# Two loading queues, a reordered weight split and shifted warm-up matmuls in a two-layer transformer kernel

## The edit

The two token tiles are loaded through two queues, SyncE's and ScalarE's. Behind them ScalarE's queue carries the first pair's weights, SyncE's the identity and the second pair's weights, now in three parts with a semaphore each. The output weights, `rows` and `had` move back in SyncE's order. ScalarE's and GpSimd's programs split the third pair around the first softmax. There are 11 warm-up matmuls at the start in place of 14, and 2 more after the token transposes.

```diff
@@ -34,8 +34,8 @@
 C0 = I0 // P
 I1 = 1024
 C1 = I1 // P
-WARMING = 14
-WARM_LN2, WARM_LN3, WARM_LN4 = 1, 1, 2
+WARMING = 11
+WARM_LN1, WARM_LN2, WARM_LN3, WARM_LN4 = 2, 1, 1, 2
 
 W_PART = KC * 2 * DH
 QKV_SLOTS, WO_SLOTS = 3, 2
@@ -239,6 +239,7 @@
         loaded_x = [sem(f"loaded_x{t}") for t in range(NT)]
         loaded_ident = sem("loaded_ident")
         loaded_first = [sem(f"loaded_first{n}") for n in range(3)]
+        loaded_second = [sem(f"loaded_second{n}") for n in range(3)]
         loaded_qkv = [sem(f"loaded_qkv{n}") for n in range(QKV_SLOTS)]
         loaded_wo = [sem(f"loaded_wo{n}") for n in range(WO_SLOTS)]
         loaded_mask = sem("loaded_mask")
@@ -335,7 +336,7 @@
 
         def qkv_loaded(p):
 
-            return loaded_qkv[p % QKV_SLOTS], 16 * (p // QKV_SLOTS + (p % QKV_SLOTS != 0))
+            return loaded_qkv[p % QKV_SLOTS], 16 * (p // QKV_SLOTS + (p % QKV_SLOTS == 2))
 
         def wo_loaded(p):
             return loaded_wo[p % WO_SLOTS], 16 * (p // WO_SLOTS + 1)
@@ -344,23 +345,21 @@
 
         @block.sync
         def _(sp):
-            for t in range(NT):
-                sp.dma_start(xres[:, t, :], x_v[:, t, :]).then_inc(loaded_x[t], 16)
+            sp.dma_start(xres[:, 0, :], x_v[:, 0, :]).then_inc(loaded_x[0], 16)
             sp.dma_start(ident[:, :], mats_in[:, M_ID:M_ID + P]).then_inc(loaded_ident, 16)
             for n in range(3):
-                sp.dma_start(qkv_raw[:, 0, n, :], qkv_in[0, :, n * W_PART:(n + 1) * W_PART])\
-                    .then_inc(loaded_first[n], 16)
+                sp.dma_start(qkv_raw[:, 1, n, :], qkv_in[1, :, n * W_PART:(n + 1) * W_PART])\
+                    .then_inc(loaded_second[n], 16)
             sp.dma_start(mask_f[:, :], mats_in[:, M_MASK:M_MASK + 2 * P]).then_inc(loaded_mask, 16)
             sp.dma_start(vecs[:, :], vecs_in).then_inc(loaded_vecs, 16)
-            for p in (1, 2):
-                sp.dma_start(qkv_raw[:, p, :, :], qkv_in[p]).then_inc(loaded_qkv[p], 16)
-                sp.dma_start(wo_raw[:, p - 1, :], wo_in[p - 1]).then_inc(loaded_wo[p - 1], 16)
+            sp.dma_start(qkv_raw[:, 2, :, :], qkv_in[2]).then_inc(loaded_qkv[2], 16)
+            for p in range(WO_SLOTS):
+                sp.dma_start(wo_raw[:, p, :], wo_in[p]).then_inc(loaded_wo[p], 16)
             half = PAIRS // 2
             sp.dma_start(q8_raw[:, 0:half, :], q8_in[:, 0:half, :]).then_inc(loaded_q8[0], 16)
-            sp.dma_start(rows[:, :, :], rows_in).then_inc(loaded_rows, 16)
-            sp.dma_start(had[:, :], mats_in[:, M_H:M_H + P]).then_inc(loaded_had, 16)
             later = [(q8_raw[:, half:, :], q8_in[:, half:, :], loaded_q8[1]), (ug[:, :, :, :, :], ug_in, loaded_ug),
-                     (wd_a[:, :, :], wd_in, loaded_wd), (l1w[:, :, :, :], l1w_in, loaded_l1w)]
+                     (wd_a[:, :, :], wd_in, loaded_wd), (l1w[:, :, :, :], l1w_in, loaded_l1w),
+                     (rows[:, :, :], rows_in, loaded_rows)]
             for p in range(3, PAIRS):
 
                 sp.wait_ge(wqkv_split, 3 * (p - QKV_SLOTS) + 3)
@@ -370,6 +369,7 @@
                 if later:
                     dst, src, done = later.pop(0)
                     sp.dma_start(dst, src).then_inc(done, 16)
+            sp.dma_start(had[:, :], mats_in[:, M_H:M_H + P]).then_inc(loaded_had, 16)
             p = PAIRS - 1
             sp.wait_ge(wo_split, p - WO_SLOTS + 1)
             sp.dma_start(wo_raw[:, p % WO_SLOTS, :], wo_in[p]).then_inc(loaded_wo[p % WO_SLOTS], 16)
@@ -522,6 +522,7 @@
             keep_warm(bank_o, WARMING)
             pe.wait_ge(loaded_ident, 16)
             turn_tokens(0)
+            keep_warm(bank_o, WARM_LN1)
             for which in range(3):
                 proj_tile(0, which)
             scores(0, 0)
@@ -743,13 +744,13 @@
 
             def load_table(func):
 
-                nc.scalar.activation(table[:, :], ident[:, 0:1], func)
+                nc.scalar.activation(table[:, :], ones_b[:, 0:1], func)
 
             def w_hi(p, which):
                 if p >= PAIRS:
                     return
-                if p == 0:
-                    act.wait_ge(loaded_first[which], 16)
+                if p < 2:
+                    act.wait_ge((loaded_first, loaded_second)[p][which], 16)
                 else:
                     act.wait_ge(*qkv_loaded(p))
                 if p >= 2:
@@ -817,28 +818,32 @@
                 copy(z_hi[:, :, :], two(bank_z[:, :])).then_inc(zhi_done, 1)
 
 
-            act.wait_ge(loaded_ident, 16)
+            act.dma_start(xres[:, 1, :], x_v[:, 1, :]).then_inc(loaded_x[1], 16)
+            for n in range(3):
+                act.dma_start(qkv_raw[:, 0, n, :], qkv_in[0, :, n * W_PART:(n + 1) * W_PART])\
+                    .then_inc(loaded_first[n], 16)
+            act.wait_ge(ones_ready, 1)
             load_table(ACT.Exp)
             for which in range(3):
                 w_hi(0, which)
             ln_hi(0)
-            w_hi(1, 0)
             for which in range(3):
+                w_hi(1, which)
                 proj_part(0, which)
-                if which < 2:
-                    w_hi(1, which + 1)
+            w_hi(2, 0)
+            exps(0, 0)
+            exps(0, 1)
+            w_hi(2, 1)
+            proj_part(1, 0)
+            o_hi(0)
+            pt_part(0, 0)
+            proj_part(1, 1)
+            w_hi(2, 2)
+            pt_part(0, 1)
+            proj_part(1, 2)
             act.wait_ge(cam_arg, 1)
             nc.scalar.activation(cam[:, 1:2], cam[:, 0:1], ACT.Exp, scale=-1.0).then_inc(cam_exp, 1)
-            o_hi(0)
-            exps(0, 0)
-            exps(0, 1)
-            proj_part(1, 0)
-            pt_part(0, 0)
-            proj_part(1, 1)
-            w_hi(2, 0)
-            pt_part(0, 1)
-            proj_part(1, 2)
-            w_hi(2, 1)
+            o_hi(1)
             for p in range(1, PAIRS - 1):
                 exps(p, 0)
                 if p >= 2:
@@ -854,11 +859,8 @@
                 proj_part(p + 1, 0)
                 if 2 <= p <= 5:
                     fp8_magnitude()
-                w_hi(*((p + 2, 0) if p >= 2 else (2, 2)))
+                w_hi(p + 2, 0)
                 proj_part(p + 1, 1)
-                if p == 1:
-                    o_hi(1)
-                    w_hi(3, 0)
                 w_hi(p + 2, 1)
                 w_hi(p + 2, 2)
                 o_hi(p + 1)
@@ -1326,22 +1328,22 @@
             for p in range(2):
                 for which in range(3):
                     w_lo(p, which)
-            o_lo(0)
+            w_lo(2, 0)
             normalise(0, 0)
             normalise(0, 1)
-            w_lo(2, 0)
             w_lo(2, 1)
+            o_lo(0)
+            w_lo(2, 2)
+            o_lo(1)
             for p in range(1, PAIRS):
                 if p < PAIRS - 1:
                     normalise(p, 0)
                 if 2 <= p < PAIRS - 1:
                     o_lo(p)
                 normalise(p, 1)
-                if p <= 2:
-                    w_lo(p + 1, 2)
-                if p in (1, PAIRS - 1):
+                if p == PAIRS - 1:
                     o_lo(p)
-                for which in range(2 if p == 1 else 3):
+                for which in range(3):
                     w_lo(p + 2, which)
                 if p == PAIRS - 2:
```

## The computation

```python
x = x + attn(layernorm(x), W_K, W_Q, W_V, W_O)
# attn:
k = einsum('ihd,bpd->biph', W_K, x); q = ...W_Q...; v = ...W_V...
scores = einsum('biph,biqh->biqp', k, q)
attn = softmax((scores * mask - 1e10 * (1 - mask)) / sqrt(d_head))
z = einsum('biqp,biph->biqh', attn, v)
out = einsum('df,bqf->bqd', W_O, z_flat)
# then: quantised feed-forward, a second attention, a rotated feed-forward
...
```

## The kernel as it stood

| | |
|---|---|
| time, median of 3 runs | 138.25 us (138.01 to 138.39) |
| the profiled execution's own time | 137.92 us |
| its span on the slowest core (core 4) | 136.1 us |
| spans of the 8 cores | 133.6 to 136.1 us |
| TensorE matmul busy, share of the span | 125.6 us, 92% |
| ScalarE / VectorE / GpSimd busy | 88.9 / 91.2 / 80.8 us |
| mean granted TensorE clock of the cores | 0.985 to 1.000 |

### One profiled run, no edit

One profiled execution on the slowest core, in us unless ns is written; L12 is line 12 of the kernel. 1 busy time (PEld: TensorE's weight loads), 2 busy tenths in 40 slices (PEclk: granted clock), 3 DMA queues, 4 the chain that ended last, 5 costly groups with the idle time before them and its releaser, 6 DMA issues.

```text
span 136.1 us, 2617 instructions; the slowest of 8 cores (133.6 to 136.1 us)
## 1 busy us (share of the span) xinstructions
PE 125.6 (92%) x878; PEld 109.4 (80%) x878; DVE 91.2 (67%) x297; ACT 88.9 (65%) x242; POOL 80.8 (59%) x89
## 2 busy tenths in 40 slices
PE   5939499999999999999999989989999999899992
PEld 2429499989999999999999968739977976538990
DVE  2722565787778969789787585665749569595741
ACT  3152765899898898888967476575574433788540
POOL 0082972769898778496689983039960796007300
PEclk9999869999999999999999999999999999999999
DMA  3899999950799999950200000000000000000001
GB/s 101 171 269 323 353 284 368 335 194 8 246 284 270 323 306 342 336 217 5 77 2 2 0 0 5 0 0 0 0 5 0 0 0 0 0 0 0 7 0 39
DMA packets 4477, 16.57 MB, mean 122 GB/s; under 512 B 624, under 2 KB 1392, under 8 KB 3824
## 3 DMA queue, kind: packets, MB, share of 16 engines
q1 hardware_dynamic: 4464, 16.41, 38.4%
HBM read 16.28 MB, written 0.13 MB: 121 GB/s over the span
## 4 chain that ended last, share of the span: by engine, by line
PE 73%; DVE 8%; DMA 6%; ACT 4%; POOL 3%; SPq 2%; issue 2%; POOLq 0%; DVEq 0%
PE bank_pj L384 23%; PE bank_o L384 13%; DMA qkv_raw<-in_qkv 6%; PE bank_s L384 6%; PE bank_t L463 4%; PE bank_z L384 4%; PE bank_s L452 3%; PE bank_pj L585 3%; PE bank_pj L714 3%; PE bank_m L384 2%; POOL wqkv_lo L1291 2%; PE bank_z L479 2%; PE bank_z L714 2%; PE bank_m L714 1%; PE bank_pj L664 1%
## 5 line engine op out<-in xcount | busy, mean ns | idle before, releaser
L1291 POOL TENSOR_TENSOR wqkv_lo<-qkv_raw,wqkv_hi 128x512 fp32r<-128x512 f32 x24 | 30.4, 1289 | 16.7 <-ACT wqkv_hi L742 16.7
L384 PE MATMUL bank_pj<-xt_hi,wqkv_hi 128*128 128x256 f32 x64 | 19.0, 304 | 2.3 <-ACT xt_hi L742 2.3
L742 ACT ACTIVATE wqkv_hi<-qkv_raw 128x512 fp32r<-128x512 f32 x24 | 14.4, 624 | 6.6 <-DMA qkv_raw<-in_qkv 6.6
L796 ACT ACTIVATE prob<-prob,nbias 128x128 f32<-128x128 f32 (+1 forms) x32 | 14.2, 447 | 5.8 <-DVE nbias L1054 5.8
L384 PE MATMUL bank_pj<-xt_hi,wqkv_lo 128*128 128x256 f32 x64 | 17.9, 287 | 0.0
L384 PE MATMUL bank_pj<-xt_lo,wqkv_hi 128*128 128x256 f32 x64 | 17.9, 287 | 0.0
L1311 POOL TENSOR_SCALAR probn<-prob,rinv 128x128 f32<-128x128 f32 (+1 forms) x30 | 12.5, 428 | 6.8 <-DVE rinv L1062 6.6
L384 PEld LDWEIGHTS bank_pj<-xt_hi,wqkv_hi 128*128 128x128 f32 x64 | 12.4, 197 | 2.5 <-ACT wqkv_hi L742 2.5
L1054 DVE CUSTOM_DVE_ANT_0 prob<-bank_s,mask_f 128x128 f32<-128x128 f32 (+1 forms) x32 | 10.1, 356 | 6.2 <-PE bank_s L384 6.2
L384 PEld LDWEIGHTS bank_pj<-xt_lo,wqkv_hi 128*128 128x128 f32 x64 | 12.4, 196 | 0.0
L384 PEld LDWEIGHTS bank_pj<-xt_hi,wqkv_lo 128*128 128x128 f32 x64 | 12.2, 194 | 0.0
(11 more groups left out here) (269 smaller groups left out, 413.4 us busy)
## 6 DMA issues: line engine op xcount, KB each, us to landing
qkv_raw<-in_qkv SPq DMA_DIRECT2D x7, 768.0 KB, 13.6
q_raw<-in_q SPq DMA_DIRECT2D x2, 1152.0 KB, 12.3
wo_raw<-in_wo SPq DMA_DIRECT2D x8, 256.0 KB, 7.6
ug<-in_ug SPq DMA_DIRECT2D x1, 2048.0 KB, 12.0
l1w<-in_l1w SPq DMA_DIRECT2D x1, 1280.0 KB, 12.7
wd_a<-in_wd SPq DMA_DIRECT2D x1, 1024.0 KB, 13.7
qkv_raw<-in_qkv SPq DMA_DIRECT2D x3, 256.0 KB, 5.0
rows<-in_rows SPq DMA_DIRECT2D x1, 512.0 KB, 14.1
```

The source lines that it names most:

```text
L384: mm = nc.tensor.matmul(dst, lhs, rhs, start=start and n == 0, stop=stop and n == len(pairs) - 1)
L742: return nc.scalar.activation(dst, src, ACT.Copy, **kw)
L796: a = nc.scalar.activation(prob[:, u % 2, cs], prob[:, u % 2, cs], ACT.Exp, bias=nbias[:, u, qt:qt + 1], scale=-1.0, accum_out=rsum[:, u, ...
L1291: return nc.gpsimd.tensor_tensor(dst, src, f32(hi), ALU.subtract)
```

## A guess before measuring

TensorE was taken to bound almost the whole kernel, so time follows when its unbroken work begins. On the slowest core -1.7 us, with 0.7 given back for a possible clock fall, left about 1.0 us of gain: 137.2 us, range 135.7 to 139.0.

## Measured

Slower: a run takes 1.8% more time than it did.

| | before | after |
|---|---|---|
| time, median | 138.32 us (138.01 to 138.51, 4 runs) | 140.34 us (140.04 to 140.40, 4 runs) |
| ratio, 95% interval | | 1.0176 (1.0127 to 1.0224) |
| the profiled execution's own time and its slowest span | 137.92 and 136.1 us | 140.40 and 138.6 us |

The medians lie 2.0 us apart; the ratio stands for some 2.4 us, its interval for 1.8 to 3.1.

What follows compares the result with a forecast made beforehand.

Steps and rivals of the forecast that it cites:

- the 0.7 put in: Ahead of the first projection: loss from a possible clock fall, 1.7 us at some two chances in five, counted as 0.7.
- The first weights land near 10.3 and the first projection starts near 11.3: Kernel start: issued about 0.9 us earlier, but shared engines delay the third part by 2.7 us, net 1.8.
- No long wait stands between projection and scores, which start near 16.1: First projection to scores: 36 matmuls of 0.12 us and an eviction, scores 0.3 us later than before.
- At some two chances in five the clock falls in the first projection, and 0.7 us is given back: First projection: longer idle time ahead can lower the clock as on core 5, 0.64 over 4.7 us, costing 1.7 us.
- Filling the gap saves the slow clock's 1.7 us in the scores: Scores, slowest core: without the 1.73 us TensorE idle ahead, the low clock, 0.51 over 3.5 us, goes, saving 1.7 us.
- The third pair's early split saves 0.3 us: Third pair's stage: splitting its weights earlier removes the 0.3 us for which that stage still stalls.
- It ends slower if the first weights come near 11.5 and the clock also falls: 139.1: Strongest slower case: shared queues bring first weights near 11.5 and the clock falls in the first projection, 139.1 us; slower overall 0.25.

## Afterwards

### Why the prediction was wrong

The change made the kernel 2.0 us slower by the medians, some 2.4 by the ratio (1.0176), where a gain of 1.0 us was forecast, and the 140.34 us lie above the range of 135.7 to 139.0. The main cause is the first weights' lateness together with what it did to TensorE's clock: the second pair's weights travelled beside the first's, the first projection began at 11.0 to 11.8 us where it had begun at 9.0 to 9.7, TensorE idled for 3.3 to 4.2 us ahead of it, and on all eight cores the clock fell to its lower level, 1.2 GHz, within the projection that followed. Undoing either half takes nearly all of the loss away. With the first pair's weights ahead of the second's on one queue the time was 138.28 us (ratio to before 1.0023, 0.9981 to 1.0065); with the idle time filled by 16 more matmuls on ones it was 138.13 us (1.0013, 0.9990 to 1.0037).

Three moments tell it: the first matmuls of the first projection, of the first scores, and of the second pair's transposes of the softmax's result. On one core (core 1) they are these, in us; behind the last one it needs 108.2 us in all of the kernels:

| kernel | first projection | first scores | second pair's transposes | between the moments |
|---|---|---|---|---|
| before | 9.38 | 15.81 | 26.68 | 6.43, 10.87 |
| changed | 11.77 | 18.97 | 30.38 | 7.20, 11.41 |
| changed, idle time filled | 11.73 | 16.60 | 28.00 | 4.87, 11.40 |
| changed, first weights alone in front | 9.18 | 15.26 | 26.68 | 6.08, 11.42 |
| changed, old order of splits | 11.65 | 18.86 | 29.70 | 7.21, 10.84 |

The forecast went by the core that ends last, core 4 before and core 1 after. Its second pair's transposes came 2.46 us later (27.92, 30.38), where 1.0 us earlier was forecast. Of these 3.5 us, 1.6 are the clock's fall (2.3 in place of the 0.7 put in), 0.9 the new order of the splits (0.57 lost where 0.3 was to be saved), 0.5 the clock's gain in the scores, and 0.5 the start of the first projection; the steps below take them one by one.

- *The first weights land near 10.3 and the first projection starts near 11.3.* Near, and half a microsecond too early: 10.73 and 11.77 on the core that ended last. Sharing is what did it, not the queue: still on ScalarE's queue, but with the second pair held until they had landed, the first projection started at 9.18 on core 1. This is what the Trainium skill says, page "DMA: Bandwidth & Descriptors", section "Issuing engines are not separate DMA queues": transfers run on the same 16 engines and interleave, whichever engine started them. The trace agrees: between 7 and 11 us the changed kernel, with two queues, moved 275 GB/s on core 1, the kernel before, with one, 267.
- *No long wait stands between projection and scores, which start near 16.1.* The wait did go: 1.89 us before, none after on core 1. But the scores began at 18.97 there, and on no core before 17.60. With the clock held up they began at 16.60, half a microsecond from the forecast and 4.87 us behind the start of the projection, where 4.8 was forecast, so the rest of the step held.
- *At some two chances in five the clock falls in the first projection, and 0.7 us is given back.* This is the step that failed. The odds were read from the kernel before, in which the clock fell there on 3 of 8 cores after 1.2 to 2.4 us of idle time. The forecast itself had the idle time grow and kept nearly the same odds. It fell on 8 of 8, after 3.3 to 4.2 us, and the price on core 1 was 7.20 - 4.87 = 2.3 us in place of 1.7 (on cores 0 and 6, where it fell later in the projection, 1.5). On cores of the kernel before where the clock fell there, the wait for the second pair hid it, as the forecast had it; nothing hid it now.
- *Filling the gap saves the slow clock's 1.7 us in the scores.* The way was right and the size was not. On core 4, with the clock low behind the scores, it took 12.08 us from there to the second pair's transposes (27.92 - 15.84); on the seven cores whose clock was full there it took 10.84 to 10.87, so the low clock cost 1.2 us and not 1.7. After, on core 1, it took 11.41, as the new order added 0.54. And the slow stretch was not removed, only moved from behind the scores to ahead of them, and from one core to all.
- *The third pair's early split saves 0.3 us.* Wrong in sign. The stop at the second pair's transposes stayed (0.37 before, 0.38 after on core 1), and a new one of 0.64 us came: ScalarE's split of a third-pair weight stands in front of the eviction of the second pair's Q, for which TensorE waits. With the old order put back alone the kernel took 139.68 us (1.0123, 1.0057 to 1.0189), and that stage 10.84 us in place of 11.41.
- *It ends slower if the first weights come near 11.5 and the clock also falls: 139.1.* The clock fell, but the weights came at 10.73, so only half of this case arrived. From the forecast's own terms it adds up to some 139.4 and not 139.1 (138.25, 1.7 gained and 1.7 lost again, the weights 1.2 later than 10.3). The time lies above both although the weights came earlier, by the three sizes above: the clock's fall cost 0.6 more, the clock held in the scores gave 0.5 less, and the new order lost some 0.6 in place of gaining 0.3.

Why did a wait that was removed not pay for the late start? The core idled before in two pieces, 1.19 us ahead of the first projection and 1.89 ahead of the scores; after, in one of 4.08. So the idle time was not saved but gathered, it grew by 1.0 us, and in one piece it cost the clock on top. The Trainium skill's page "TensorE: Matmul & The Clock Gate", section "What's actually happening", has it that the throttled state is the default and that activity releases it. The trace agrees: granted clock 0.51 between 11 and 16 us behind 4.08 us of idle time, 1.00 in the same stretch with that time filled.

### What to carry to other kernels

Two queues share the transfer engines, so a load that is needed later and is started beside one that is needed now delays the one that is needed now; order loads by need before spreading them. When a change gathers small waits into one long one ahead of dense matmul work, price the clock's fall as certain on every core, not by how often it fell after the shorter waits (here 3 of 8 cores before, 8 of 8 after), or keep the engine at work through the whole wait. A split moved earlier in an in-order engine's program moves ahead of something: look at which eviction now stands behind it. The same holds for loads on one queue: with the first weights put back ahead of the second's, and with the second's held back, the scores waited for a load of 24.5 KB that stood behind the second pair's weights.

### What the runs showed of the hardware that was not expected

- Idle time of 1.2 to 2.4 us was already followed by a lower clock on some cores and not on others: before, core 5 fell after 1.21 us and core 7 held after 2.19. After 3.3 to 4.2 us no core held.
- The three parts of one weight block, issued 0.45 us apart on one queue, did not land evenly beside the other queue's: on core 1 the first was there by 4.65 us, the second only at 9.61, the third at 10.73.
- Holding the second pair's load until the first had landed left the transfer engines at 29 GB/s for two microseconds, a busy share of 0.08: on core 1 it was issued at 8.12 us and its first part was there at 11.61. Every load behind it on that queue was held too, and VectorE stood 5.89 us for a load of 24.5 KB.
